# Two of ten one-hot lookup tables gathered in the first chunk, gather buffers for a whole chunk, and ids in a ring of single tables

## The chip, the cores and the metric

The kernel runs on one core of a Trainium2 chip, as one launch. The metric is the time of one execution on the device, in microseconds (us). The engines are TensorE (PE, matmuls and transposes into PSUM), VectorE (DVE), ScalarE (ACT), GpSimd (POOL, which here only issues the gathers) and SyncE (SP, which only issues DMAs). All DMAs run on the core's 16 DMA engines.

## What is computed

For 2048 samples, one row of 128 floats is looked up in each of 27 tables. The 27 rows of a sample are multiplied with each other, the 351 products below the diagonal and 16 dense values go through three layers.

```python
def reference(dense_ctx, ids, tbl_0, ..., tbl_26, W_top1, b_top1, W_top2, b_top2, W_top3):
    e = jnp.stack([tbl_0[ids[:, 0]], ..., tbl_26[ids[:, 26]]], axis=1)   # (2048, 27, 128)
    dot_products = jnp.einsum('bnd,bmd->bnm', e, e)
    r, c = np.tril_indices(27, k=-1)
    z = dot_products[:, c, r]                                            # (2048, 351)
    h = jnp.concatenate([z, dense_ctx], axis=1)                          # (2048, 367)
    h = jnp.maximum(h @ W_top1 + b_top1, 0.0)                            # 512
    h = jnp.maximum(h @ W_top2 + b_top2, 0.0)                            # 256
    return h @ W_top3
```

One table has 125000 rows, the others 12500, 1250 or 1000. All is float32.

## The kernel before

**Chunks.** The batch is cut into 8 chunks of 256 samples, each of two halves of 128. For a chunk, `emb` (two buffers, one for even and one for odd chunks) collects the 27 embeddings with the 128 dimensions on the partitions.

**Lookup tables.** Ten tables with 1000 rows (the lookup tables 0 to 9) are held in SBUF, 8 rows on each of 125 partitions, split in `table_hi` (ACT, L686) and `table_lo` (DVE, L736), whose sum is the table. A lookup is a product with a one-hot matrix. DVE makes the one-hots from the ids (L729): a *unit* is two one-hots of 256 columns, a table has four units, a chunk 40. PE multiplies each one-hot with the hi and the lo part (L488), 16 matmuls a table, and ACT copies the sum out (`copy_lookup`, L602). DVE runs up to four units ahead of PE (`UNIT_RING`).

**Gathers.** The other 17 tables are gathered by POOL with indirect DMAs of 128 rows (L443), one for each table and half: 34 a chunk, in ten groups (groups 0 to 4 fetch the first half with 4, 4, 3, 3 and 3 tables, groups 5 to 9 the second). A group lands in a buffer `rows[g]`, of which there are five, so group k of any chunk can be issued only when group k - 5 has been transposed (`transposed`, L439). PE transposes a group (L473), ACT copies it into `emb` (L596).

**Ids.** SP loads the ids of the lookup tables, broadcast to all partitions, in five parts of two tables each (L318, 256 KB). Part p of the next chunk is loaded when the units of part p have been made.

**Products and layers.** For each four groups of samples PE multiplies `emb` with itself (L505, 16 banks of 4 matmuls a chunk), ACT copies the result (L279), SP stores it to DRAM (L292) and loads it again in another order as `z` (L300, L303). The three layers are L522, L534 and L542.

**Order.** Each engine runs its instructions in program order, and the orders are written out by hand. In `first_order`, PE does chunk 0's 40 units and its groups 0 to 4. Then come, for each chunk c, `half_order(c, 1)`: units 0 to 23 of chunk c + 1, groups 5 to 9 of chunk c and the products of its first half; and `half_order(c + 1, 0)`: units 24 to 39 of chunk c + 1, its groups 0 to 4, the products of chunk c's second half, and from c = 1 on the layers of chunk c - 1. The products of chunk c wait for all copies into its `emb` (L500).

**The start.** SP's queue holds, in this order: index, table 0, ids, table 1, first layer's weights, table 2, ids, table 3, ids, index, and the remaining tables, each as soon as its staging place (one of four, in the second `emb` buffer) has been split (L377, L378), with the ids between them; after table 9 the ids of chunk 1 and the other weights. In chunk 0, DVE makes table k's `table_lo` and then its four units, in turn; ACT makes `table_hi` of table k + 2 before it copies table k's lookup (L703).

Of the kernel before, what the change touches and what calls it, by code (L numbers as in the profile page):

```python
# [14 lines left out]
P = 128  # L15
# [48 lines left out]
N_UNITS = N_LOOKUP * UNITS_PER_TABLE  # L64
UNIT_RING = 4

ID_PARTS = 5
TABLES_PER_PART = N_LOOKUP // ID_PARTS
UNITS_PER_PART = N_UNITS // ID_PARTS

LATE_PART = 4
# [45 lines left out]

def first_order():

    return merged(spread([("unit", 0, u) for u in range(N_UNITS)]), spread(gathers_of(0, 0), 0.05, 0.75))  # L120

# [24 lines left out]
def dlrm_tower(nc, dense_t, ids, lookup_ids, tables, w1, b1, w2, b2, w3, y_out):  # L146
# [6 lines left out]
    with ExitStack() as ctx:  # L153
# [14 lines left out]
        rows = [sbuf(f"rows{g}", [P, len(SLOTS[g]) * DIM]) for g in range(len(SLOTS))]  # L168
# [6 lines left out]
        ids_all = [sbuf(f"ids_all{part}", [P, TABLES_PER_PART, CHUNK], i32) for part in range(ID_PARTS)]  # L175
# [26 lines left out]

        usual = tower(z[:, :, :], h1_rest[:, :, :], h2_first[:, :])
# [18 lines left out]
        rows_in = [semaphore(f"rows_in{g}") for g in range(len(SLOTS))]  # L222
        transposed = semaphore("transposed")
        gather_out = semaphore("gather_out")
        ids_ready = [semaphore(f"ids_ready{part}") for part in range(ID_PARTS)]
# [26 lines left out]
        ROWS_FREE = len(SLOTS)  # L252
# [55 lines left out]
        def _(sp):  # L308
# [7 lines left out]
            def load_ids(c, part):  # L316
                src = lookup_ids[bass.ds(c, 1), part, :].rearrange("c b -> (c b)")
                sp.dma_start(ids_all[part][:, :, :].rearrange("p k b -> p (k b)"), src.partition_broadcast(P)  # L318
                             ).then_inc(ids_ready[part], 16)
# [71 lines left out]
            def next_chunk(c, p):  # L391
                prefetch_index(c + 2, p)
                for part in range(LATE_PART - 1):
                    prefetch_ids(c + 2, part)
                store_grams(c, p, 0)
                prefetch_ids(c + 2, LATE_PART - 1)

            def step(c, p):
                store_grams(c - 1, 1 - p, 1)
                for part in range(LATE_PART, ID_PARTS):  # L400
                    prefetch_ids(c + 1, part)
                load_z(c - 1, 1 - p)

                sp.wait_ge(z_ready, (c - 1) * Z_READS + DMA_FREE)
                next_chunk(c, p)
# [18 lines left out]
            for part in range(LATE_PART):  # L424
                sp.wait_ge(ids_ready[part], (N_CHUNKS + 1) * 16)
# [4 lines left out]
        def _(pool):  # L430
            def gathers(c, p, use):
# [4 lines left out]
                for k in range(N_GATHERS):  # L436
                    h, g = divmod(k, len(SLOTS))

                    pool.wait_ge(transposed, c * N_GATHERS + k + 1)  # L439
                    settle(pool)  # L440
                    for j, n in enumerate(SLOTS[g]):
                        f = ORDER[n]
                        pool.indirect_dma_start(  # L443
                            rows[g][:, j * DIM:(j + 1) * DIM], None, tables[f],
                            bass.IndirectOffsetOnAxis(index[p][:, h, f:f + 1], 0)).then_inc(rows_in[g], 16)
# [8 lines left out]
            with pool.Fori(0, N_CHUNKS // 2) as i:  # L454
                gathers(i * 2, 0, i)
                gathers(i * 2 + 1, 1, i)

        @block.tensor
        def _(pe):
# [5 lines left out]
            def gather(c, k):  # L465
# [3 lines left out]
                pe.wait_ge(rows_in[g], (c * HALVES + k // len(SLOTS) + 1) * 16 * len(SLOTS[g]))  # L469

                pe.wait_ge(gather_out, c * N_GATHERS + k + 1)
                for j in range(len(SLOTS[g])):
                    last = nc.tensor.transpose(gather_ps[k % GATHER_BANKS][:, j * P:(j + 1) * P],  # L473
                                               rows[g][:, j * DIM:(j + 1) * DIM], identity[:, :])
# [359 lines left out]
```

## Time and profile before

| | before |
|---|---|
| median of 3 runs | 398.02 us (397.71 to 398.24) |
| profiled execution, its own time | 399.84 us |
| its span | 397.7 us |
| instructions | 9233 |
| DMA traffic | 45.30 MB, 114 GB/s on average |

The profiled execution took 2.1 us more than its span. Busy time is the time in which an engine works on an instruction; issuing a DMA, waiting and branching are not counted, but for POOL, where an indirect DMA is work. The slices on the page are 40 equal parts of the span, some 10 us each. The waits name what ended an idle time last. A line number such as L488 is that of the kernel before.

### The profile page before, as it was taken

What the parts mean: (1) busy time and instruction counts of PE and PEld (TensorE: products, weight loads), DVE (VectorE), ACT (ScalarE), POOL (GpSimd) and SP (SyncE); (2) the same over time, 40 slices, a digit from 0 to 9 for tenths busy, and PEclk for the clock granted to TensorE, in tenths of its full rate; (3) what the DMA queues carried; (4) which work ended last, traced back from release to release, by engine and by line L of the source; (5) the groups of instructions that cost most, each with busy time, mean ns of one, the idle gap of its engine ahead of it and who ended that gap; (6) DMA issues with size and microseconds to landing.
All of it is one profiled execution on the core that took longest, in us unless ns stands there. A gap on an engine that the chain in (4) does not pass through costs nothing.

```text
span 397.7 us, 9233 instructions
## 1 busy us (share of the span) xinstructions
PE 364.3 (92%) x3024; PEld 348.0 (87%) x3024; DVE 229.8 (58%) x687; ACT 179.6 (45%) x382; POOL 262.1 (66%) x279
## 2 busy tenths in 40 slices
PE   0765799999999999999999999999999999998587
PEld 0665599999999999989998999989998999987555
DVE  2788987678762686448762776357653775211010
ACT  2344434544463445434454446344553446356223
POOL 5777737777777777777777777777777777740000
PEclk9889999999999999999999999999999999999889
DMA  7999641654375327532455317431564227422300
GB/s 179 231 229 239 177 107 54 161 115 130 74 179 119 92 55 169 121 98 70 118 130 117 91 53 192 102 112 53 137 127 104 89 66 180 91 79 40 62 12 1
DMA packets 69933, 45.30 MB, mean 114 GB/s; under 512 B 54854, under 2 KB 58310, under 8 KB 69911
## 3 DMA queue, kind: packets, MB, share of 16 engines
q1 hardware_dynamic: 59577, 26.86, 29.5%
q0 software_dynamic: 8704, 17.84, 17.0%
q10 hardware_dynamic: 1630, 0.31, 0.5%
q8 instruction: 12, 0.20, 0.2%
q14 instruction: 10, 0.08, 0.1%
HBM read 39.02 MB, written 5.98 MB: 113 GB/s over the span
## 4 chain that ended last, share of the span: by engine, by line
PE 83%; DMA 8%; DVE 3%; ACT 2%; SPq 2%; issue 1%; ACTq 1%
PE lookup_ps L488 34%; PE gram_ps L505 25%; PE layer_ps L522 8%; PE layer_ps L534 7%; PE gather_ps L473 7%; DMA emb<-tbl 6%; DVE one_hot L729 2%; PE layer_ps L542 2%; DVE table_lo L736 1%; DMA gram_dram<-gram 1%; SPq L369 1%; SPq L324 1%; ACT table_hi L686 1%; ACT z_hi L610 0%; ACT emb L596 0%
## 5 line engine op out<-in xcount | busy, mean ns | idle before, releaser
L443 POOL DMA_INDIRECT rows<-tbl,index x272 | 261.3, 961 | 90.7 <-issue 80.4
L729 DVE TENSOR_SCALAR one_hot<-ids_all,row_number 125x256 fp32r<-125x256 int32 x648 | 206.9, 380 | 106.6 <-PE lookup_ps L488 102.6
L488 PE MATMUL lookup_ps<-one_hot,table_hi 125*128 125x256 f32 x640 | 178.9, 310 | 21.2 <-DVE one_hot L729 20.2
L488 PE MATMUL lookup_ps<-one_hot,table_lo 125*128 125x256 f32 x640 | 162.1, 283 | 0.0
L488 PEld LDWEIGHTS lookup_ps<-one_hot,table_hi 125*128 125x128 f32 x640 | 123.4, 193 | 26.8 <-issue 21.5
L488 PEld LDWEIGHTS lookup_ps<-one_hot,table_lo 125*128 125x128 f32 x640 | 123.3, 193 | 0.2
L505 PE MATMUL gram_ps<-emb 128*108 128x108 f32 x1024 | 116.5, 258 | 1.5 <-issue 0.8
L505 PEld LDWEIGHTS gram_ps<-emb 128*108 128x108 f32 x1024 | 108.9, 174 | 2.2 <-ACT emb L596 1.0
L279 ACT COPY gram<-gram_ps 108x432 f32<-108x432 f32 x128 | 66.6, 520 | 88.5 <-PE gram_ps L505 84.4
L596 ACT ACTIVATE emb<-gather_ps 128x384 f32<-128x384 f32 (+1 forms) x80 | 42.8, 534 | 21.6 <-PE gather_ps L473 18.2
L473 PE MATMUL gather_ps<-identity,rows 128*128 128x128 f32 x272 | 43.5, 276 | 2.1 <-DMA rows<-tbl,index 1.5
L602 ACT ACTIVATE emb<-lookup_ps 128x256 f32<-128x256 f32 x80 | 30.7, 384 | 20.2 <-PE lookup_ps L488 20.2
L473 PEld LDWEIGHTS gather_ps<-identity,rows 128*128 128x128 f32 x272 | 32.1, 142 | 2.7 <-DMA rows<-tbl,index 1.7
L522 PE MATMUL layer_ps<-z_hi,w_hi 128*128 128x256 f32 (+2 forms) x96 | 27.4, 285 | 1.9 <-DVE z_lo L743 1.9
L522 PE MATMUL layer_ps<-z_lo,w_hi 128*128 128x256 f32 (+2 forms) x96 | 27.1, 283 | 0.0
L522 PE MATMUL layer_ps<-z_hi,w_lo 128*128 128x256 f32 (+2 forms) x96 | 27.1, 282 | 0.0
L534 PE MATMUL layer_ps<-z,w_sb 128*128 128x256 f32 x84 | 22.4, 406 | 4.3 <-ACT z L633 4.3
L534 PEld LDWEIGHTS layer_ps<-z,w_sb 128*128 128x128 f32 x84 | 16.7, 206 | 6.9 <-ACT z L633 4.5
L633 ACT ACTIVATE z<-layer_ps,b_sb 128x256 f32<-128x256 f32 x21 | 9.1, 473 | 27.9 <-PE layer_ps L522 20.7
L522 PEld LDWEIGHTS layer_ps<-z_hi,w_hi 128*128 128x128 f32 (+2 forms) x96 | 18.3, 191 | 2.4 <-issue 2.4
L686 ACT ACTIVATE table_hi<-emb 125x1024 fp32r<-125x1024 f32 x10 | 10.6, 1058 | 20.5 <-DMA emb<-tbl 20.5
L522 PEld LDWEIGHTS layer_ps<-z_lo,w_hi 128*128 128x128 f32 (+2 forms) x96 | 18.4, 192 | 0.0
(35 smaller groups left out, 105.6 us busy)
## 6 DMA issues: line engine op xcount, KB each, us to landing
ids_all<-lookup_ids SPq DMA_DIRECT2D x44, 256.0 KB, 4.0
gram_dram<-gram SPq DMA_DIRECT2D x62, 91.1 KB
emb<-tbl SPq DMA_DIRECT2D x10, 448.0 KB
rows<-tbl,index POOLq DMA_INDIRECT x272
z<-gram_dram SPq DMA_DIRECT2D x14, 117.0 KB
z<-gram_dram SPq DMA_DIRECT2D x7, 104.0 KB
emb<-w SPq DMA_DIRECT2D x3, 192.0 KB
emb<-tbl SPq DMA_DIRECT2D x10, 52.0 KB
```

Of the source, the lines that this page charges most:

```text
L279: nc.scalar.copy(gram[h][:, :, :, t:t + T_PER_BANK], src).then_inc(gram_out, 1)
L443: pool.indirect_dma_start(rows[g][:, j * DIM:(j + 1) * DIM], None, tables[f], bass.IndirectOffsetOnAxis(index[p][:, h, f:f + 1], 0)).then_ ...
L473: last = nc.tensor.transpose(gather_ps[k % GATHER_BANKS][:, j * P:(j + 1) * P], rows[g][:, j * DIM:(j + 1) * DIM], identity[:, :])
L488: last = nc.tensor.matmul(lookup_ps[k % LOOKUP_BANKS], table[:, k, row, :], one_hot[u % UNIT_RING][:, r, :], start=(row == 0 and table is ...
L505: last = nc.tensor.matmul(gram_ps[b % GRAM_BANKS][0:COLS, t * COLS:(t + 1) * COLS], group, group, start=True, stop=True)
L522: last = nc.tensor.matmul(layer_ps[bank][:, j * CHUNK:(j + 1) * CHUNK], w_half[0:K_ROWS[k], k, o * P:(o + 1) * P], z_half[0:K_ROWS[k], k, ...
L534: last = nc.tensor.matmul(layer_ps[o][:, 0:CHUNK], w2_sb[:, k, o * P:(o + 1) * P], to.h1[k], start=(k == 0), stop=(k == o1_tiles - 1))
L596: nc.scalar.activation(dst, src, ACT.Copy).then_inc(gather_out, 1)
L602: nc.scalar.activation(emb[p][:, :, len(GATHER) + k, :], src, ACT.Copy).then_inc(lookup_out, 1)
L633: last = nc.scalar.activation(to.h1[o], layer_ps[bank][:, j * CHUNK:(j + 1) * CHUNK], ACT.Relu, bias=b1_sb[:, o:o + 1])
L686: nc.scalar.activation(table_hi[:, k, :, :].rearrange("p r d -> p (r d)"), stage(k % STAGES), ACT.Copy).then_inc(table_hi_ready, 1)
L729: last = nc.vector.tensor_scalar(one_hot[u % UNIT_RING][:, r, :], table_ids, row_number[0:LOOKUP_PARTS, row:row + 1], None, ALU.is_equal)
```

## The change

It has three parts. (1) In chunk 0, the last two lookup tables (8 and 9) are not looked up by one-hots: `first_order` has 32 units, and POOL gathers the two tables' rows for both halves with four more indirect DMAs, issued between group 4 and group 5 of chunk 0, into `extra_rows`. PE transposes them at the end of `first_order` in the lookup banks, ACT copies them. The tables themselves are still loaded and split, and used from chunk 1 on. (2) There are ten `rows` buffers, so that a group waits for the same group of the chunk before. (3) The ids of one table are one load of 128 KB, into a ring of five; the ids of table k are loaded when the units of the table five places ahead in the ring have been made. To make room, the descriptor space of POOL's DMAs shrinks from 8192 to 4096 bytes a partition. SP's order changes: the loop loads the ids of tables 5 to 9 and of the chunk after's table 0 ahead of its index, those of tables 1 to 3 ahead of the store of the second half, that of table 4 behind it.

```diff
+FIRST_LOOKUP = N_LOOKUP - HALVES
+EXTRA = list(range(FEATURES - HALVES, FEATURES))
+FIRST_UNITS = FIRST_LOOKUP * UNITS_PER_TABLE
-ID_PARTS = 5
-TABLES_PER_PART = N_LOOKUP // ID_PARTS
+IDS_RING = N_LOOKUP // 2
...
 def first_order():
-    return merged(spread([("unit", 0, u) for u in range(N_UNITS)]), spread(gathers_of(0, 0), 0.05, 0.75))
+    order = merged(spread([("unit", 0, u) for u in range(FIRST_UNITS)]), spread(gathers_of(0, 0), 0.05, 0.85))
+    return order + [("extra", 0, h) for h in range(HALVES)]
...
-        rows = [sbuf(f"rows{g}", [P, len(SLOTS[g]) * DIM]) for g in range(len(SLOTS))]
+        rows = [sbuf(f"rows{k}", [P, len(SLOTS[k % len(SLOTS)]) * DIM]) for k in range(N_GATHERS)]
...
-        ids_all = [sbuf(f"ids_all{part}", [P, TABLES_PER_PART, CHUNK], i32) for part in range(ID_PARTS)]
+        ids_all = [sbuf(f"ids_all{i}", [P, CHUNK], i32) for i in range(IDS_RING)]
...
+        extra_rows = [h1_rest[:, 0, :], h2_first[:, :]]
...
-        ROWS_FREE = len(SLOTS)
+        ROWS_FREE = N_GATHERS
...
-            def prefetch_ids(c, part):
-                sp.wait_ge(unit_ready, (c - 1) * N_UNITS + (part + 1) * UNITS_PER_PART)
+            def prefetch_ids(c, k):
+                sp.wait_ge(unit_ready, units_before(c) + (k - IDS_RING + 1) * UNITS_PER_TABLE)
                 settle(sp)
-                load_ids(c, part)
+                load_ids(c, k)
...
-                if k - 1 < ID_PARTS:
+                if k < IDS_RING:
                     load_ids(0, k - 1)
-            for part in range(ID_PARTS):
-                prefetch_ids(1, part)
+                    load_ids(0, k)
+                elif k < FIRST_LOOKUP:
+                    prefetch_ids(0, k)
+            for k in range(IDS_RING):
+                used = k + IDS_RING if k + IDS_RING < FIRST_LOOKUP else k
+                sp.wait_ge(unit_ready, (used + 1) * UNITS_PER_TABLE)
+                load_ids(1, k)
...
             def next_chunk(c, p):
+                for k in range(IDS_RING, N_LOOKUP):
+                    prefetch_ids(c + 1, k)
+                prefetch_ids(c + 2, 0)
                 prefetch_index(c + 2, p)
-                for part in range(LATE_PART - 1):
-                    prefetch_ids(c + 2, part)
                 store_grams(c, p, 0)
-                prefetch_ids(c + 2, LATE_PART - 1)
             def step(c, p):
+                for k in range(1, IDS_RING - 1):
+                    prefetch_ids(c + 1, k)
                 store_grams(c - 1, 1 - p, 1)
-                for part in range(LATE_PART, ID_PARTS):
-                    prefetch_ids(c + 1, part)
+                prefetch_ids(c + 1, IDS_RING - 1)
                 load_z(c - 1, 1 - p)
...
+            def gather_extra(h):
+                for j, n in enumerate(EXTRA):
+                    pool.indirect_dma_start(
+                        extra_rows[h][:, j * DIM:(j + 1) * DIM], None, tables[ORDER[n]],
+                        bass.IndirectOffsetOnAxis(index[0][:, h, ORDER[n]:ORDER[n] + 1], 0)).then_inc(extra_in[h], 16)
...
+                    if k == len(SLOTS):
+                        for extra in extras:
+                            gather_extra(extra)
...
+            def extra(h):
+                pe.wait_ge(extra_in[h], 16 * len(EXTRA))
+                pe.wait_ge(lookup_out, FIRST_LOOKUP + h + 1)
+                for j in range(len(EXTRA)):
+                    last = nc.tensor.transpose(lookup_ps[h][:, j * P:(j + 1) * P],
+                                               extra_rows[h][:, j * DIM:(j + 1) * DIM], identity[:, :])
+                last.then_inc(extra_done, 1)
...
+            def copy_extra(h):
+                act.wait_ge(extra_done, h + 1)
+                dst = emb[0][:, h * HALF_LANE:(h + 1) * HALF_LANE, EXTRA[0]:EXTRA[-1] + 1, :]
+                src = lookup_ps[h].rearrange("d (f t s) -> d f t s", f=len(EXTRA), s=GROUP)
+                nc.scalar.activation(dst.rearrange("d t f s -> d f t s"), src, ACT.Copy).then_inc(lookup_out, 1)
...
                 table_low(k)
-                for u in range(k * UNITS_PER_TABLE, (k + 1) * UNITS_PER_TABLE):
-                    make_unit(0, u)
+                if k < FIRST_LOOKUP:
+                    for u in range(k * UNITS_PER_TABLE, (k + 1) * UNITS_PER_TABLE):
+                        make_unit(0, u)
...
-    nc = bacc.Bacc("TRN2", target_bir_lowering=False, num_devices=1, dynamic_dma_scratch_size=8192)
+    nc = bacc.Bacc("TRN2", target_bir_lowering=False, num_devices=1, dynamic_dma_scratch_size=4096)
```

## Rows read from the trace of the kernel before

**Rows 1.** The page: busy time, PE's tenths in 40 slices, the gathers' queue (packets, MB, share).

```profile
PE 364.3 (92%) x3024; PEld 348.0 (87%) x3024; DVE 229.8 (58%) x687; ACT 179.6 (45%) x382; POOL 262.1 (66%) x279
PE   0765799999999999999999999999999999998587
...
q0 software_dynamic: 8704, 17.84, 17.0%
```

**Rows 2.** Windows: PE, PEld, DVE, ACT, POOL busy, PE's clock, DMA share, GB/s.

```profile
35.00:40.00 5.00, 3.54 (x26) 3.26 (x27) 4.69 (x13) 2.79 (x5) 3.78 (x5) 1.00 1.02 232
...
45.00:50.00 5.00, 2.97 (x20) 2.27 (x18) 5.00 (x13) 0.77 (x2) 3.29 (x4) 1.00 0.37 116
```

**Rows 3.** Timeline of DVE: start us, us, instruction, idle time before it.

```profile
40.74 1.27 DVE L736 TENSOR_TENSOR table_lo<-emb,table_hi 125x1024 fp32r<-125x1024 f32 x1
41.94 2.64 DVE L729 TENSOR_SCALAR one_hot<-ids_all,row_number 125x256 fp32r<-125x256 int32 x8
...
49.44 5.86 DVE L729 TENSOR_SCALAR one_hot<-ids_all,row_number 125x256 fp32r<-125x256 int32 x22
```

**Rows 4.** Timeline of ACT: table_hi of tables 6 and 9.

```profile
36.06 1.06 ACT L686 ACTIVATE table_hi<-emb 125x1024 fp32r<-125x1024 f32 x1 [2.26 <-DMA emb<-tbl]
...
43.73 1.06 ACT L686 ACTIVATE table_hi<-emb 125x1024 fp32r<-125x1024 f32 x1 [0.77 <-DMA emb<-tbl]
```

**Rows 5.** Timeline of PE: first matmul of table 9, and of chunk 1.

```profile
50.19 0.36 PE L488 MATMUL lookup_ps<-one_hot,table_hi 125*128 125x256 f32 x1 [1.07 <-DVE one_hot L729]
...
52.29 0.36 PE L488 MATMUL lookup_ps<-one_hot,table_hi 125*128 125x256 f32 x1
```

**Rows 6.** Timeline of SP's queue: loads of tables 6 to 9, two each.

```profile
21.58 13.66 SPq L324 DMA_DIRECT2D emb<-tbl  x8
```

**Rows 7.** DMA queues of 0 to 60 us: packets, MB, share of 16 engines.

```profile
q1 hardware_dynamic: 4679, 9.08, 64.9%
q0 software_dynamic: 1184, 2.43, 17.2%
```

**Rows 8.** DMA queue 1 (SP's) of 50 to 60 us.

```profile
q1 hardware_dynamic: 1104, 0.79, 34.7%
```

**Rows 9.** Timeline of POOL: gathers 1, 34, 35, 76 and 272.

```profile
3.92 1.10 POOL L443 DMA_INDIRECT rows<-tbl,index  x1 [2.34 <-issue]
...
48.26 0.95 POOL L443 DMA_INDIRECT rows<-tbl,index  x1 [0.30 <-issue]
55.23 0.95 POOL L443 DMA_INDIRECT rows<-tbl,index  x1 [6.03 <-PE gather_ps L473]
...
106.86 0.95 POOL L443 DMA_INDIRECT rows<-tbl,index  x1 [0.30 <-issue]
...
352.64 0.95 POOL L443 DMA_INDIRECT rows<-tbl,index  x1 [0.30 <-issue]
```

**Rows 10.** POOL's waits, whole span: us in total, times, longest.

```profile
POOL rows L443 <- PE gather_ps L473: 10.3, 15, 6.0
```

**Rows 11.** Timeline of PE: transposes of groups (0,0), (1,6), (2,1), (2,6), (7,9).

```profile
16.15 0.89 PE L473 MATMUL gather_ps<-identity,rows 128*128 128x128 f32 x4 [1.51 <-DMA rows<-tbl,index]
...
93.00 0.60 PE L473 MATMUL gather_ps<-identity,rows 128*128 128x128 f32 x4
...
111.75 0.60 PE L473 MATMUL gather_ps<-identity,rows 128*128 128x128 f32 x4
...
136.91 0.60 PE L473 MATMUL gather_ps<-identity,rows 128*128 128x128 f32 x4
...
360.44 0.52 PE L473 MATMUL gather_ps<-identity,rows 128*128 128x128 f32 x3 [0.17 <-ACT emb L596]
```

**Rows 12.** Queue 0 (POOL's) in two windows, 57.0 to 57.4 and 355 to 362 us.

```profile
q0 software_dynamic: 25, 0.04, 40.1%
...
q0 software_dynamic: 9, 0.01, 0.3%
```

**Rows 13.** Timeline of SP's queue: last z load of a round.

```profile
134.27 0.48 SPq L303 DMA_DIRECT2D z<-gram_dram  x1
```

More of the change, by code:

```diff
@@ L221, in dlrm_tower @@
         index_ready = [semaphore(f"index_ready{p}") for p in range(2)]
-        rows_in = [semaphore(f"rows_in{g}") for g in range(len(SLOTS))]
+        rows_in = [semaphore(f"rows_in{k}") for k in range(N_GATHERS)]
         transposed = semaphore("transposed")
         gather_out = semaphore("gather_out")
-        ids_ready = [semaphore(f"ids_ready{part}") for part in range(ID_PARTS)]
+        extra_in = [semaphore(f"extra_in{h}") for h in range(HALVES)]
+        extra_done = semaphore("extra_done")
+        ids_ready = [semaphore(f"ids_ready{i}") for i in range(IDS_RING)]
         unit_ready = semaphore("unit_ready")
@@ L422, in _ @@
                 load_pairs(sp, 1, k, final, final_z_ready)
-            for part in range(LATE_PART):
-                sp.wait_ge(ids_ready[part], (N_CHUNKS + 1) * 16)
+            sp.wait_ge(ids_ready[0], ids_loads(N_CHUNKS, 0) * 16)
             sp.wait_ge(index_ready[N_CHUNKS % 2], (N_CHUNKS // 2 + 1) * 16)
@@ L430, in _, with gathers @@
         def _(pool):
-            def gathers(c, p, use):
+            def gather_extra(h):
[3 more added lines that the diff above has]
+                        bass.IndirectOffsetOnAxis(index[0][:, h, ORDER[n]:ORDER[n] + 1], 0)).then_inc(extra_in[h], 16)
+            def gathers(c, p, use, extras=()):
                 pool.wait_ge(index_ready[p], (use + 1) * 16)
@@ L443, in gathers @@
                         pool.indirect_dma_start(
-                            rows[g][:, j * DIM:(j + 1) * DIM], None, tables[f],
-                            bass.IndirectOffsetOnAxis(index[p][:, h, f:f + 1], 0)).then_inc(rows_in[g], 16)
+                            rows[k][:, j * DIM:(j + 1) * DIM], None, tables[f],
+                            bass.IndirectOffsetOnAxis(index[p][:, h, f:f + 1], 0)).then_inc(rows_in[k], 16)
             nc.gpsimd.iota(row_number_int[:, :], [[1, PART_ROWS]], base=0, channel_multiplier=PART_ROWS
@@ L453, in _ @@
                                     base=0, pattern=[[-1, P]], channel_multiplier=1).then_inc(consts_ready, 1)
-            with pool.Fori(0, N_CHUNKS // 2) as i:
-                gathers(i * 2, 0, i)
-                gathers(i * 2 + 1, 1, i)
+            gathers(0, 0, 0, range(HALVES))
+            gathers(1, 1, 0)
+            with pool.Fori(0, N_CHUNKS // 2 - 1) as i:
+                gathers(i * 2 + 2, 0, i + 1)
+                gathers(i * 2 + 3, 1, i + 1)
         @block.tensor
@@ L566, in _ @@
                     gather(c, k)
+                elif what == "extra":
+                    extra(k)
                 else:
-                    if c == 0 and k % UNITS_PER_TABLE == 0:
+                    if k % UNITS_PER_TABLE == 0:
                         pe.wait_ge(table_hi_ready, k // UNITS_PER_TABLE + 1)
@@ L700, in _ @@
                     copy_gather(c, c, k)
+                elif what == "extra":
+                    copy_extra(k)
                 elif part == UNITS_PER_TABLE - 1:
```

44 lines of the change are left out of this document (27 added, 17 removed).

## The prediction

> **What bounds the kernel now.** The page first: TensorE (PE) is busy 92% of the span, and its row of tenths shows a solid middle with two gaps, the first 50 us and the last 40 [rows 1]. So only two things can shorten the run: less PE work in the middle, or less idle time at the ends. The windows of 5 us say what the head waits for. Up to about 44 us the DMA engines are full (share 1.02, 232 GB/s), then they are not (0.37 in 45 to 50 us), and PE is still idle two fifths of the time, while VectorE (DVE) is busy 5.00 of 5.00 us [rows 2]. So the head has a DMA part and then a DVE part. The DVE timeline shows the second as a regular beat: a table_lo of 1.2 us, then the table's eight one-hots in 2.5 us, 3.75 us a table (40.74 to 48.24 us is two of them); from 49.44 on, 22 one-hots run without a table_lo between [rows 3]. PE needs about 2.1 us for a table's 16 matmuls (50.19 to 52.29 us for table 9) and so waits for each. At 52.29 us PE starts the first unit of chunk 1 [rows 5]; from there to about 350 us its tenths read 9 throughout [rows 1].
>
> The second view is GpSimd's (POOL), which issues the gathers, 34 DMAs a chunk, 272 in all, and is called 66% busy. That number misleads: behind every gather stand 0.3 us in which nothing is waited for, so one gather costs 1.255 us (from the 35th at 55.23 to the 272nd at 352.64 us, 297.41 / 237) [rows 9]. All its waits for PE together are 10.3 us, 6.03 of them in one wait ahead of the 35th gather [rows 9, 10]; what is left has at most 0.3 us a piece, which is the gap itself. So **POOL runs without a stop from 55 to 354 us**, 42.7 us a chunk against 43.9 us for PE (the same group of chunks 1 and 2 is transposed at 93.00 and 136.91 us [rows 11]). PE never waits for rows in the middle, but only by a margin, and the margin has to be read at each group of gathers.
>
> **The margin.** A gather has 32 packets (8704 / 272) [rows 1]. Of the 35th, issued at 55.23 us, 25 land between 57.0 and 57.4 us: 2.1 us from start to landed on a quiet DMA. Of the last, issued at 352.64 us into z loads, 9 packets land after 355.0 us: 2.4 to 2.9 us [rows 9, 12]. Group 1 of chunk 2 ends with the 76th gather, at 106.86 + 2.1 = 109.0 us, and PE transposes it at 111.75: margin 2.8 us, the smallest of the 80 groups. Group 6 of chunk 1 (59th gather, 55.23 + 24 x 1.255 = 85.4 us) has 5.4 us, the last group of all has 360.44 - 354.7 = 5.7 us [rows 9, 11].
>
> **The change part by part.**
>
> *Two tables leave chunk 0's lookup.* 16 one-hots go from DVE, 32 matmuls from PE. DVE was the late one here, so its time counts: 2 x 2.53 = 5.1 us. Both table_lo stay, and now stand in a row ahead of chunk 1's first one-hots. From the old 40.74 us: table_lo 7, one-hots 7 until 44.49, table_lo 8 and 9 until 46.9, one unit 0.65: chunk 1's first unit on PE at 47.5 instead of 52.29, 4.8 us sooner [rows 3, 5]. In their place stand 4 transposes (0.6 us, as each x4 in [rows 11]) and two ACT copies of 256 columns (table_hi's 1024 take 1.06 us [rows 4]), which run while DVE makes the two table_lo: hidden; without that cover 1.5 us.
>
> *Less id traffic ahead of the tables.* A table is 512 KB, an id load was 262 KB for two tables and is 131 KB for one. Ahead of table 6 stand 6 small loads instead of 5 large (-525 KB), ahead of table 9 8 instead of 5 (-262 KB). Over the first 60 us queue 1 moved 9.08 of 11.5 MB, so of 232 GB/s some 180 were its own [rows 2, 7]: table 6 lands 2.9 us sooner, table 9 1.45. That the queue and not the issue decides is seen on table 6: issued at 21.58, its table_hi starts at 36.06 us, as the data comes [rows 4, 6]. The DVE chain starts with table 6 and gains 2.4 (it must first end table 5); it is then caught by table 9: landed at 43.7 - 1.45 = 42.3, table_hi 1.06, table_lo 1.2, one unit 0.65: 45.2 us [rows 4]. DVE then feeds three units at 0.64 us where PE wants 0.48, 0.3 us lost. **PE starts chunk 1 some 4.8 to 7.1 us sooner; I take 6.7.** Do 1 KB rows per partition cost more than 2 KB ones? w2's 512 KB go in 1 KB rows, and in their window queue 1 takes 34.7% of 160 engine-us for 0.79 MB, 70 a MB; over the first 60 us, mostly 4 KB rows, 64.9% of 960 for 9.08 MB, 69 a MB [rows 7, 8]. No cost; if they did cost twice, table 9 would come 2.9 us later and the start would still gain some 4 us.
>
> The Trainium skill (DMA: Bandwidth & Descriptors, section Bandwidth) speaks against this part: it tells to batch DMAs to 1 MiB, and gives 138 GB/s for 64 KB against 341 for 1 MB. By the lower of these as an estimate, eight id loads of 131 KB would take 7.6 us instead of 4.5, and the start would gain 3 us less; the trace does not agree, since queued loads ran at 230 GB/s whatever their size.
>
> *Rows for a whole chunk.* What it removes is POOL's wait of 6.03 us ahead of the 35th gather; no other wait of over 0.3 us exists. *The extras* put 4 gathers in: 4 x 1.255 = 5.0 us. They are issued as 18th to 21st, from 26 to 32 us, and are wanted at 42 us; the worst latency, the first group's on full DMA (fourth gather at 3.92 + 3 x 1.3 = 7.8 us, transposed on landing at 16.15: 8.3 us), still fits [rows 9, 11]. Chunk 1's first gather, now the 39th, starts at 48.26 + 5 x 1.255 = 54.5 us instead of 55.23. **POOL gains 0.7 us, PE 6.7.** POOL's head ran at (48.26 - 3.92) / 33 = 1.34 a gather, 3.0 us over its later step; that excess may go to 0 or double, so POOL's shift lies between -2.3 and +3.7 us [rows 9].
>
> *What is late next.* The rows. Margins shrink by 6.0 us: PE begins to wait in chunk 1's second half (5.4 - 6.0) and has waited 6.0 - 2.8 = 3.2 us when it has passed group 1 of chunk 2. Behind that the margins grow again by 1.2 us a chunk, and the last group has 5.7 - 6.0 + 3.2 = 2.9 us. So the gain is not PE's 6.7 but **2.8 + 0.7 = 3.5 us**, set by POOL. The gathers now meet the gram stores, which PE times; with the 2.4 to 2.9 us of the last gather instead of 2.1 it is 3.2 to 2.7. I take 3.2.
>
> *Ids on SP.* 88 loads instead of 44, 0.35 us each, on a queue with long waits. The tightest is table 5's: behind the z loads (the last of one round leaves SP at 134.75 us [rows 13]); 4 us later it has landed, and DVE wants it when PE is at unit 16 of 24 in the half that starts at about 132 us, so near 146: 7 us of cover; if it is gone, each missing us costs one per chunk. The index load moves behind one id load, a half-chunk ahead of its use. *The smaller descriptor space* (8192 to 4096): no row shows POOL waiting for it; the nearest is the 3.0 us of excess at the head, so 0 to 3 us; 0 taken.
>
> **The sum.** Profiled execution 399.84 us (span 397.7 and 2.1 around it) - 3.2 = 396.6. That execution is 1.8 us above the median of the three, 398.02; against the median: **394.8 us**.
>
> **Rivals.**
> (a) *POOL does not limit*: its head runs without the excess, or rows land sooner. Then the whole 6.7 us come: 391.3. For it: the excess falls in the time of full DMA, which gets lighter. Against: it needs POOL's 0.7 to become 3.9. 10%.
> (b) *The start does not move*: table 9 still comes at 43.7 us or later and small id loads hold it up, or a gather is late in chunk 0 because DMA is full anyway. Group 3 is now wanted after 20 units instead of 22, at about 30 us; its last gather is the 14th, at 3.92 + 13 x 1.34 = 21.4 us, and 8.3 us of latency leave 0.3. Gain 0 to 1: 397 to 398. 8%.
> (c) *Slower*: POOL's gather gets dearer, by the halved descriptor space or by writing to more buffers. It decides when one costs more than 1.255 + 3.5 / 76 = 1.30 us; at 1.35 the 276th would be issued at 376 us where PE wants it at 358, and the end would move by 15 us or more. For it: POOL has 2.8 us of margin and none else. Against: gathers in flight were few after 55 us, one or two at 2.1 us each. 9%. The Trainium skill (DMA: Bandwidth & Descriptors, section SWDGE vs HWDGE vs iDMA) places those descriptors in rings in SBUF, 16 bytes each; as an estimate 4096 bytes hold 256 per engine, some 28 gathers, and no such wait would come.
> (d) *One-hots wait for ids* in the loop: 1 us a chunk takes the gain, 2 us end at 402. 5%.
>
> **The numbers.** The forecast (gain 1.2 to 5.5 us) has 68%, (a) 10, (b) 8, (c) 9, (d) 5. A measurement of this kernel tells 0.2% (0.8 us) from no change. Faster: forecast, (a), part of (b) and (d): 0.82; same 0.08; slower 0.10. The range takes in (a) whole and reaches up into (b), leaving out (c) and (d): 391.3 to 397.4.
>
> **What would show it.** PE's first unit of chunk 1 at 45 to 46 us; the extras' transposes near 43; POOL without a wait of over 1 us in 4 to 355 us and its 39th gather at 54 to 55; PE waiting for rows between 80 and 110 us, 2 to 4 us in all, where there was nothing. If PE shows no such waits, the margin was misread; if POOL's step is over 1.26 us, (c); if DVE waits for ids after 60 us, (d).

## The result and the profile after

| | before | after |
|---|---|---|
| median of the comparison, 8 runs each | 397.52 us (396.27 to 398.24) | 411.36 us (410.11 to 412.33) |
| profiled execution, its span | 399.84, 397.7 us | 410.60, 408.8 us |
| instructions | 9233 | 9299 |
| DMA traffic | 45.30 MB | 44.47 MB |

The ratio is 1.0348, 95% interval 1.0327 to 1.0368: **the changed kernel is 13.8 us slower**, where 3.2 us of gain had been forecast. In the changed kernel the one-hot line is L792 (before: L729), table_lo L799, the lookup matmuls L526, the transposes of a group L511, those of the extras L538, the gathers L479, and DVE's loop over pairs of chunks L842.

The page of the kernel after, parts 1, 2 and 3:

```profile
PE 368.0 (90%) x2996; PEld 350.5 (86%) x2996; DVE 223.9 (55%) x671; ACT 179.8 (44%) x382; POOL 265.7 (65%) x283
PE   1577799999999999959999999959999999998587
...
PEclk9999899999999999989999999988999999999879
...
GB/s 166 229 236 222 178 87 109 112 133 126 136 103 84 123 114 103 96 108 85 124 103 88 128 104 112 107 105 79 103 114 101 123 89 102 70 39 37 49 24 0
...
q0 software_dynamic: 8832, 18.11, 17.5%
...
q14 instruction: 20, 0.16, 0.1%
```

Beside [rows 1], PE's first five slices are a little fuller (15777 against 07657). But the solid middle has two new holes, a 5 in the 18th slice (about 174 to 184 us) and one in the 27th (266 to 276 us), each with a dip in PE's clock beside it. What stands idle there is not a buffer or a transfer. DVE's waits between 60 and 350 us, of after (engine, line, releaser: us in total, times, longest):

```profile
DVE one_hot L792 <- PE lookup_ps L526: 93.9, 120, 4.2
DVE one_hot L792 <- issue: 15.7, 8, 6.3
```

and of before:

```profile
DVE one_hot L729 <- PE lookup_ps L488: 100.9, 118, 4.2
...
DVE one_hot L729 <- issue: 1.7, 7, 0.6
```

"issue" is time in which the profile shows nothing that the engine waited for. It went from 1.7 to 15.7 us, nearly all in two pieces of 5.99 and 6.32 us. DVE's timeline after, around both:

```profile
172.92 0.65 DVE L792 TENSOR_SCALAR one_hot<-ids_all,row_number 125x256 fp32r<-125x256 int32 x2 [1.28 <-PE lookup_ps L526]
179.56 3.78 DVE L792 TENSOR_SCALAR one_hot<-ids_all,row_number 125x256 fp32r<-125x256 int32 x12 [5.99 <-issue]
...
273.97 3.67 DVE L792 TENSOR_SCALAR one_hot<-ids_all,row_number 125x256 fp32r<-125x256 int32 x12 [6.32 <-issue]
```

The same place before has eight one-hots in one run:

```profile
175.26 2.43 DVE L729 TENSOR_SCALAR one_hot<-ids_all,row_number 125x256 fp32r<-125x256 int32 x8 [1.28 <-PE lookup_ps L488]
```

The chain that ended last, after, 170 to 186 us (start us, us, what), says where in the program the gap lies:

```profile
173.24 0.34 DVE one_hot L792
173.57 2.79 issue
176.37 0.10 DVEq L842
176.46 2.99 issue
179.45 0.05 DVEq L788
179.50 0.06 issue
179.56 0.12 DVE one_hot L792
...
180.23 1.87 PE lookup_ps L526 x8
```

L842 is the loop statement, L788 the wait of the first unit in its body. So DVE stands 2.8 us ahead of the branch and 3.0 us behind it. The loop has three iterations, hence two back edges (jumps from its last instruction to its first); the second shows 2.71 and 3.41 us. In the same 16 us queue 14, one of the two DMA queues that bring instructions, moved four packets of 8 KB; over the run it moved 20, against 10 before. (The other, queue 8, moved 12 in both kernels.)

What it costs on PE: four units of lead are soon used up, then PE idles 4.25 us to 180.23 us and 4.57 us to 274.64 us, and then works on at half clock. Windows of after (columns as in [rows 2]):

```profile
180.00:182.00 2.00, 1.77 (x9) 1.64 (x10) 2.00 (x7) 0.00 (x0) 1.67 (x2) 0.74 0.24 70
182.00:184.00 2.00, 2.00 (x12) 2.00 (x11) 1.34 (x5) 0.42 (x1) 1.41 (x2) 0.50 0.28 70
184.00:186.00 2.00, 2.00 (x20) 2.00 (x19) 1.39 (x4) 1.07 (x3) 1.43 (x2) 0.91 0.47 94
```

The whole difference adds up by PE's transposes. Group (3,5), that is group 5 of chunk 3, came 2.33 us sooner than before (176.47 to 174.14), (3,6) 3.98 us later, (5,5) still 3.98 later, (5,6) 11.12, and the last group 11.25 (360.44 to 371.69). So one edge costs 6.3 us, the other 7.1, and 2.3 us are all that was left of the gain. The sum, 11.1, is the difference of the two spans (408.8 - 397.7). The medians differ by 2.7 us more, mostly since the profile of before is a late one of its kernel (399.84 against a median of 397.52), and that of after an early one (410.60 against 411.36).

The head, after. DVE:

```profile
17.59 2.43 DVE L792 TENSOR_SCALAR one_hot<-ids_all,row_number 125x256 fp32r<-125x256 int32 x8 [5.01 <-DMA ids_all<-lookup_ids]
...
44.16 2.40 DVE L799 TENSOR_TENSOR table_lo<-emb,table_hi 125x1024 fp32r<-125x1024 f32 x2
46.49 1.79 DVE L792 TENSOR_SCALAR one_hot<-ids_all,row_number 125x256 fp32r<-125x256 int32 x6
```

PE:

```profile
44.87 0.38 PE L538 MATMUL lookup_ps<-identity,h_rest 128*128 128x128 f32 x2
45.60 0.41 PE L538 MATMUL lookup_ps<-identity,h_first 128*128 128x128 f32 x2 [0.35 <-ACT emb L656]
47.24 0.35 PE L526 MATMUL lookup_ps<-one_hot,table_hi 125*128 125x256 f32 x1 [1.23 <-DVE one_hot L792]
```

The two table_lo in a row, the extras beside them and chunk 1's first unit are as predicted in form. New is DVE's wait of 5.01 us for the ids of table 1, which before came in one load with those of table 0 and now stand in SP's queue behind table 2.

### The profile page after: what moved, and what is told of

Its sections match the earlier page's. It is cut to its first block, busy times and chain, and to the rows that moved or that the text cites. A ratio compares the mean times of both kernels' runs of the same rounds, so it can differ in the third digit from the quotient of the medians.

```text
span 408.8 us, 9299 instructions
## 1 busy us (share of the span) xinstructions
PE 368.0 (90%) x2996; PEld 350.5 (86%) x2996; DVE 223.9 (55%) x671; ACT 179.8 (44%) x382; POOL 265.7 (65%) x283
## 2 busy tenths in 40 slices
DMA packets 75111, 44.47 MB, mean 109 GB/s; under 512 B 55478, under 2 KB 69046, under 8 KB 75079
## 4 chain that ended last, share of the span: by engine, by line
PE 72%; DVE 6%; POOL 6%; issue 6%; DMA 5%; ACT 1%; SPq 1%; ACTq 1%; DVEq 0%; POOLq 0%
PE lookup_ps L526 29%; PE gram_ps L553 21%; PE layer_ps L570 7%; PE layer_ps L582 7%; POOL rows L479 6%; PE gather_ps L511 6%; DVE one_hot L792 4%; DMA ids_all<-lookup_ids 2%; DVE table_lo L799 2%; PE layer_ps L590 2%; DMA gram_dram<-gram 1%; DMA rows<-tbl,index 1%; SPq L388 1%; SPq L343 1%; DVE w_lo L831 0%
## 5 line engine op out<-in xcount | busy, mean ns | idle before, releaser
L479 POOL DMA_INDIRECT rows<-tbl,index x272 | 261.2, 960 | 84.8 <-issue 82.7
L792 DVE TENSOR_SCALAR one_hot<-ids_all,row_number 125x256 fp32r<-125x256 int32 x632 | 201.4, 378 | 128.3 <-PE lookup_ps L526 106.4
L526 PE MATMUL lookup_ps<-one_hot,table_hi 125*128 125x256 f32 x624 | 178.3, 315 | 25.4 <-DVE one_hot L792 25.4
L526 PE MATMUL lookup_ps<-one_hot,table_lo 125*128 125x256 f32 x624 | 161.4, 287 | 0.0
L526 PEld LDWEIGHTS lookup_ps<-one_hot,table_hi 125*128 125x128 f32 x624 | 123.0, 197 | 31.4 <-issue 14.3
L526 PEld LDWEIGHTS lookup_ps<-one_hot,table_lo 125*128 125x128 f32 x624 | 123.1, 197 | 0.2
L553 PE MATMUL gram_ps<-emb 128*108 128x108 f32 x1024 | 118.3, 261 | 1.5 <-issue 0.8
L553 PEld LDWEIGHTS gram_ps<-emb 128*108 128x108 f32 x1024 | 110.8, 177 | 2.2 <-ACT emb L650 1.0
L511 PE MATMUL gather_ps<-identity,rows 128*128 128x128 f32 x272 | 44.4, 280 | 5.0 <-DMA rows<-tbl,index 4.4
L511 PEld LDWEIGHTS gather_ps<-identity,rows 128*128 128x128 f32 x272 | 32.7, 145 | 6.1 <-DMA rows<-tbl,index 5.1
L570 PEld LDWEIGHTS layer_ps<-z_hi,w_lo 128*128 128x128 f32 (+2 forms) x96 | 18.3, 191 | 0.0
```

The costliest lines, as they stand in the source:

```text
L479: pool.indirect_dma_start(rows[k][:, j * DIM:(j + 1) * DIM], None, tables[f], bass.IndirectOffsetOnAxis(index[p][:, h, f:f + 1], 0)).then_ ...
L526: last = nc.tensor.matmul(lookup_ps[k % LOOKUP_BANKS], table[:, k, row, :], one_hot[u % UNIT_RING][:, r, :], start=(row == 0 and table is ...
L553: last = nc.tensor.matmul(gram_ps[b % GRAM_BANKS][0:COLS, t * COLS:(t + 1) * COLS], group, group, start=True, stop=True)
L570: last = nc.tensor.matmul(layer_ps[bank][:, j * CHUNK:(j + 1) * CHUNK], w_half[0:K_ROWS[k], k, o * P:(o + 1) * P], z_half[0:K_ROWS[k], k, ...
L792: last = nc.vector.tensor_scalar(one_hot[u % UNIT_RING][:, r, :], table_ids, row_number[0:LOOKUP_PARTS, row:row + 1], None, ALU.is_equal)
```

## The experiments

Two questions: what makes the back edge late (experiments 1 to 5), and where the head's gain would have gone without it (6 to 10). Medians of before on the same chip were 397.65 to 398.30 us. Five kernels have one run each and no interval: a_pad8, a_pad4, b_less8, b_less8_len2 and b_len2. There the gaps in the trace decide, and the times only agree with them. In the expectations a page is a block of 256 instructions (see 5), and theory F is that the back edge waits for instructions.

**1. DVE's loop of one chunk for each iteration**, in the changed kernel (a_dve1) and in the kernel before (b_dve1). The same instructions run; the loop's code is half as long.

```diff
-            with dve.Fori(0, N_CHUNKS // 2 - 1) as i:
-                run(i * 2, loop_steps)
+            with dve.Fori(0, N_CHUNKS - 2) as i:
+                run(i, half_order(1, 1) + half_order(2, 0))
```

> The changed kernel, but DVE's loop has one chunk per iteration (6 iterations of about 130 instructions instead of 3 of 259). Nothing else changes. Theory F (instruction fetch at the back edge of DVE's loop): the two gaps of 6.0 and 6.3 us on DVE, and with them PE's idle time of 4.3 and 4.6 us and the half clock behind it, vanish; PE's time from group 1 of chunk 2 to the end falls by 13.4 us, total near 411.4 - 13.4 = 398.0 of the changed kernel's state, that is 2 to 3 us below the kernel before, 394.5 to 396. Rival I (the id ring, or id waits in the loop) and rival D (POOL's halved descriptor space): the time stays at 410 to 412, since both are still in.

> The kernel before, with the same edit of DVE's loop (one chunk per iteration). Theory F: nothing to win, the kernel before had no gap of over 0.6 us on DVE that waits for nothing; 397 to 398. If shorter loops were faster in themselves, it would be below 396.

Measured: a_dve1 397.91 us, ratio to before 0.9997 (0.9973 to 1.0021); b_dve1 397.22, ratio 0.9983 (0.9955 to 1.0012). No gap is left on DVE (issue 2.5 us in all, at most 0.6). So the 13.8 us all hang on DVE's loop. But a_dve1 had been expected at 394.5 to 396 us and came later: **without the slow loop the change is worth nothing**, and that is the second question.

**2. Already satisfied waits ahead of the loop**, on semaphores that have long been reached. They assemble to 8 instructions (a_pad8) or 4 (a_pad4, range(8)).

```diff
             run(0, first_steps)
+            for n in range(16):
+                dve.wait_ge(row_number_ready, 1)
```

> The changed kernel with 16 waits on a semaphore that has long been reached (8 instructions) ahead of DVE's loop. The loop's body then starts at DVE's instruction 199, as in the kernel before (191 in the changed one), and keeps its 259 instructions (before: 257). If the place of the loop in the program decides whether the fetch is late: no gap at the back edges, about 397 us. If its length of 259 decides: both gaps stay, about 411 us.

> The changed kernel with four DVE instructions (eight satisfied waits) ahead of its loop: it starts at 195, between the slow 191 and the fast 199. No theory says on which side it falls; it narrows where the line lies. Either about 398 or about 411, nothing between.

Measured: 398.13 and 396.73 us. No gap, though the body of the loop is the changed kernel's. Moving it by four instructions ends the slowdown.

**3. Place without length**: before, with eight one-hots of chunk 0 fewer ahead of the loop (b_less8), so that in chunk 0 tables 1 and 2 are looked up in part with stale one-hots.

```diff
-                for r in range(UNIT_ROWS):
+                for r in range(1 if isinstance(c, int) and c == 0 and 4 <= u < 12 else UNIT_ROWS):
```

> The kernel before, with eight DVE instructions fewer ahead of its loop (in chunk 0, the second one-hot of units 4 to 11 is left out, so tables 1 and 2 use stale one-hots there and chunk 0's outputs are not the reference's). The loop is untouched (257 instructions) but starts at DVE's instruction 191, as in the changed kernel, not 199. Theory F by place: two gaps of about 6 us on DVE that wait for nothing appear at 170 to 180 and 260 to 275 us, and the time goes to 409 to 411. If it takes 259 instructions as well: no gap, 395 to 398.

Measured: 396.18 us, no gap. The loop starts where the changed kernel's does, and the edge is fast: the place of the start alone is not enough.

**4. Place and length, and length alone**: the kernel before with four satisfied waits in the loop (two instructions), once on top of 3 (b_less8_len2), once alone (b_len2).

```diff
                 run(i * 2, loop_steps)
+                for n in range(4):
+                    dve.wait_ge(row_number_ready, 1)
```

> The kernel before, with eight one-hot operations of chunk 0 left out ahead of VectorE's loop (so part of the output isn't computed) and four already satisfied waits added in the loop, which assemble to two more instructions. The loop now stands at instructions 191 to 449, as in the changed kernel, and touches three pages of 256. Page theory: two gaps of about 6 us on VectorE with no releaser, at the two back edges, and about 13 us more than the same kernel without the waits (396.2): 407 to 411 us; the instruction queue moves about 20 packets. Rival, something of the change itself (the ring, the extra gathers, the ten buffers) is needed: no gap, 396 to 397 us, 10 or 11 packets.

> The kernel before with the same four satisfied waits in VectorE's loop and nothing left out: instructions 199 to 457, as long as the changed kernel's loop but eight later, so it touches two pages. Page theory: no gap, as before, 397 to 398 us. Rival, the length of 259 or the waits themselves make the back edge late: two gaps and about 410 us.

Measured: **410.66 us** and 398.71 us. b_less8_len2 has no part of the change in it, and has the changed kernel's slowdown. Its waits between 60 and 350 us, its page, its DVE timeline:

```profile
DVE one_hot L729 <- issue: 15.5, 5, 6.9
```

```profile
q14 instruction: 20, 0.16, 0.1%
```

```profile
179.82 3.68 DVE L729 TENSOR_SCALAR one_hot<-ids_all,row_number 125x256 fp32r<-125x256 int32 x12 [6.78 <-issue]
...
274.65 3.40 DVE L729 TENSOR_SCALAR one_hot<-ids_all,row_number 125x256 fp32r<-125x256 int32 x12 [6.95 <-issue]
```

b_len2, equally long, eight instructions later:

```profile
DVE one_hot L729 <- issue: 5.6, 5, 1.4
```

```profile
q14 instruction: 10, 0.08, 0.1%
```

**5. The positions together.** DVE's instructions counted from 0 in the assembled program; the packets are those of queue 14:

| kernel | loop, first to last | length | packets | gaps |
|---|---|---|---|---|
| before | 199 to 455 | 257 | 10 | none |
| after | 191 to 449 | 259 | 20 | 5.99, 6.32 us |
| a_pad4 | 195 to 453 | 259 | 11 | none |
| a_pad8 | 199 to 457 | 259 | 11 | none |
| b_less8 | 191 to 447 | 257 | 10 | none |
| b_less8_len2 | 191 to 449 | 259 | 20 | 6.78, 6.95 us |
| b_len2 | 199 to 457 | 259 | 10 | none |
| one_loop2 (below) | 200 to 458 | 259 | 10 | none |

One reading fits all eight: instructions are held in blocks of 256, two at a time, and a block begins at B. Only a loop that starts ahead of B and has an instruction at B + 256 or later touches three blocks. Of the two slow kernels, start 191 asks for B of at least 192, and end 449 for at most 193; with either, every fast loop stays inside two blocks, b_less8's by one or two instructions. Why a block begins there, and not at a multiple of 256 of this count, stays open; the blocks themselves are inferred from the eight loops and not seen in a trace. The Trainium skill (Runtime: NRT & Kernel Launch, section Instruction fetch mechanics) gives the rule: most engines hold 512 instructions in two blocks of 256, read ahead in sequence, and a taken branch to one that is not held must wait for a DMA. By that rule, the trace agrees: at the changed kernel's edges stand two waits of 2.71 to 3.41 us one after the other, with four packets of 8 KB, which is two blocks at the 16 KiB that the Trainium skill gives for one.

**6. Ids of table 1 ahead of table 1's load**, on top of a_dve1 (a_ids1).

```diff
+            load_ids(0, 1)
...
-                    load_ids(0, k - 1)
+                    load_ids(0, k)
```

> As a_dve1, and the ids of table 1 are loaded ahead of table 1 instead of behind table 2. DVE's wait of 5.0 us for them at 12.6 us goes, the one-hots of table 7 and PE's start of chunk 1 (47.2 us) come 2 to 4 us sooner. Theory P (POOL's stream of gathers then decides): the total stays within 0.5 us of a_dve1, and PE waits 2 to 4 us more for rows between 80 and 115 us. Rival (POOL has slack left): the total falls by the same 2 to 4 us.

Measured: 398.37 us, ratio 0.9993 (0.9956 to 1.0029). DVE's wait for ids is gone, but PE starts chunk 1 at 45.94 us, only 0.7 us ahead of a_dve1 (46.62), and runs at a clock of 0.50 from 47 to 49 us where a_dve1 has 1.00, so that it reaches group (0,5) at 48.50 us, behind a_dve1's 48.28. PE then waits for rows at the same group, until 109.60 us (a_dve1: 109.00). Both kernels are held by the rows; what an earlier start alone would buy, this run does not show.

**7. Where a_dve1's head start goes.** Groups on PE in b_dve1 and a_dve1, which differ by the change alone:

| group transposed | b_dve1 | a_dve1 | sooner by |
|---|---|---|---|
| (1,0) | 71.82 | 67.85 | 3.97 |
| (2,0) | 106.77 | 102.79 | 3.98 |
| (2,1) | 110.18 | 109.00 | 1.18 |
| (2,2) | 114.35 | 114.82 | -0.47 |

PE of a_dve1:

```profile
102.79 0.66 PE L511 MATMUL gather_ps<-identity,rows 128*128 128x128 f32 x4
109.00 0.66 PE L511 MATMUL gather_ps<-identity,rows 128*128 128x128 f32 x4 [2.59 <-DMA rows<-tbl,index]
114.82 0.49 PE L511 MATMUL gather_ps<-identity,rows 128*128 128x128 f32 x3
```

The four microseconds are given back within 12: 2.8 between (2,0) and (2,1), waiting for rows, and 1.65 behind it, at half clock. The window of 110 to 114 us in a_dve1 and, below, in b_dve1:

```profile
110.00:114.00 4.00, 4.00 (x26) 4.00 (x25) 1.04 (x3) 1.65 (x4) 3.05 (x4) 0.57 0.20 53
```

```profile
110.00:114.00 4.00, 4.00 (x40) 4.00 (x40) 2.43 (x7) 2.67 (x6) 2.83 (x3) 1.00 0.82 187
```

Why POOL has gained so little by then: in b_dve1, a usual run, its wait ahead of the 35th gather is 3.98 us, not the 6.03 of [rows 9]:

```profile
53.56 0.95 POOL L443 DMA_INDIRECT rows<-tbl,index  x1 [3.98 <-PE gather_ps L473]
```

a_dve1's 39th gather, which fetches the same rows, starts at 53.31 us. So the four extra gathers (5.0 us) cost all that the ten buffers gave back, and POOL is 0.25 us ahead; at the last gather (351.46 against 351.07) it is behind.

**8. One part at a time**, with the loop of one chunk: five rows buffers with the extras (x_rows5); ten buffers and the ring without the extras (n_rows); and that with table 1's ids early (n_ids1).

```diff
-        rows = [sbuf(f"rows{k}", [P, len(SLOTS[k % len(SLOTS)]) * DIM]) for k in range(N_GATHERS)]
+        rows = [sbuf(f"rows{g}", [P, len(SLOTS[g]) * DIM]) for g in range(len(SLOTS))]
```

```diff
-FIRST_LOOKUP = N_LOOKUP - HALVES
+FIRST_LOOKUP = N_LOOKUP
...
-            gathers(0, 0, 0, range(HALVES))
+            gathers(0, 0, 0)
```

> As a_dve1 (the change, DVE's loop one chunk per iteration), but with the five rows buffers of the kernel before: the part 'rows for a whole chunk' undone alone. Theory: with the four extra gathers in between, POOL reaches chunk 1's first group at 52 to 54 us, after group 5 of chunk 0 has been transposed (48.3 us in a_dve1), so the five buffers stop it no more: POOL's waits for PE under 1 us, same time as a_dve1 (397.9 within 0.6). Rival (the ten buffers carry part of the gain): POOL stands still for 2 us or more before 60 us and the total rises by as much, to 400.

> As a_dve1, but all ten tables of chunk 0 are looked up by one-hots and no extra gather exists: the part 'two tables gathered' undone alone; ten rows buffers and the id ring stay. Theory: POOL runs without its 6 us wait and is 5 to 6 us earlier from chunk 1 on, PE starts chunk 1 at 51 to 52 us and never waits for rows: the gain of POOL is of no use, 397.5 to 398.5, as before. Rival (the gathers and not PE's start hold the head back in the kernel before too): below 396.

> As n_rows (no extra gathers, ten rows buffers, id ring, DVE's loop one chunk per iteration), with the ids of table 1 loaded ahead of table 1 as in a_ids1. n_rows was 2 us slower than the kernel before. Theory: that came from the ring's second id load behind table 2 (DVE's wait of 4.5 us for ids); here it is gone: 397.5 to 398.3. Rival (smaller id loads or the order of the loop cost it): still 399.5 to 400.

Measured: x_rows5 397.35 us, ratio 1.0001 (0.9979 to 1.0022); n_rows 400.01, 1.0072 (1.0049 to 1.0095); n_ids1 397.12, 0.9981 (0.9959 to 1.0002). Beside the extras the ten buffers do nothing, since PE passes the groups early enough and POOL never waits over 0.3 us. Without the extras they free POOL (76th gather at 98.23 us in n_rows) and nobody is waiting. n_rows had been expected as fast as before and missed; the ring's order costs it 2.9 us (n_rows less n_ids1, on two chips; 3.6 by their ratios to before). DVE in n_rows, then in n_ids1:

```profile
17.54 2.64 DVE L792 TENSOR_SCALAR one_hot<-ids_all,row_number 125x256 fp32r<-125x256 int32 x8 [4.54 <-DMA ids_all<-lookup_ids]
```

```profile
12.31 2.52 DVE L792 TENSOR_SCALAR one_hot<-ids_all,row_number 125x256 fp32r<-125x256 int32 x8
```

**9. Fewer gathers for POOL.** One table gathered in chunk 0 instead of two (one), with one-chunk loops; the same with the loop of two chunks as it was (one_loop2); and a_ids1 with four gathers of chunk 1 left out (pool4b), so that those rows keep chunk 0's data: 5.0 us less for POOL ahead of group (2,1), and the same work for PE.

```diff
-FIRST_LOOKUP = N_LOOKUP - HALVES
-EXTRA = list(range(FEATURES - HALVES, FEATURES))
+FIRST_LOOKUP = N_LOOKUP - 1
+EXTRA = [FEATURES - 1]
```

```diff
+                        if j == 3 and isinstance(c, int) and c == 1:
+                            continue
```

> As a_ids1, but only one table (the last) is gathered in chunk 0, with two extra gathers instead of four; its two transposes go where its lookup would be. Theory P (the later of two streams decides): POOL is 2.5 us earlier than in a_ids1, PE's start of chunk 1 some 2.5 us later, at about 49.5 us, and the two meet without a wait of over 1 us at group 1 of chunk 2, so also without the half clock behind it; 395 to 396.5, 2 us below a_ids1 and the kernel before. Rival (a fixed loss in the change outside these streams): 398, as a_ids1.

> As a_ids1, but the fourth gather of groups 0, 1, 5 and 6 of chunk 1 is left out (those rows then hold the data of chunk 0, the outputs of chunk 1 are not the reference's): 5.0 us less work for POOL ahead of group 1 of chunk 2, PE's work is unchanged. Theory P: PE's wait of 4.1 us for rows at 105 to 109 us, and the half clock behind it (1.6 us), vanish; total 5 us or so below a_ids1, 392 to 394. Rival (the wait is a chance of the DMA traffic there, not POOL's rate): the total stays at 398.

> One table gathered in the first chunk, two gathers fewer in all, ids of table 1 ahead of table 1, and VectorE's loop as the kernel before has it, of two chunks for each iteration; it stands at 200 to 458. Page theory: no gap, and the time of the same kernel with a loop of one chunk, 395 us, ratio to before 0.990 to 0.996. Rival, a loop of 259 instructions is late anywhere: two gaps of 6 us and about 407 us.

Measured: one 395.15 us, ratio **0.9937 (0.9912 to 0.9963)**; pool4b 394.22, 0.9924 (0.9893 to 0.9954); one_loop2 394.23, **0.9917 (0.9886 to 0.9948)**. With two gathers fewer, PE starts chunk 1 at 46.75 us (one_loop2) and meets its rows in time; groups (2,0) to (2,2) in one_loop2:

```profile
102.99 0.60 PE L511 MATMUL gather_ps<-identity,rows 128*128 128x128 f32 x4
...
106.40 0.60 PE L511 MATMUL gather_ps<-identity,rows 128*128 128x128 f32 x4
...
110.57 0.50 PE L511 MATMUL gather_ps<-identity,rows 128*128 128x128 f32 x3
```

No wait, 3.8 us ahead of b_dve1 at all three; the span is 3.1 us shorter (392.5 against 395.6). Both versions beat both kernels. pool4b starts chunk 1 at 44.59 us, 2.5 sooner than one, and its wait for rows at (2,1) is 0.21 us; its median is 0.9 us lower, less than the spread of either (391.52 to 396.09, and 392.32 to 395.76).

**10. The kernel before with one table gathered and nothing else of the change** (b_one): five buffers, two-table id loads, 8192 bytes, a loop of one chunk.

```diff
+FIRST_UNITS = N_UNITS - UNITS_PER_TABLE
...
+    order = merged(spread([("unit", 0, u) for u in range(FIRST_UNITS)]), spread(gathers_of(0, 0), 0.05, 0.85))
+    return order + [("extra", 0, 0)]
```

> The kernel before with one thing taken from the change: one table (the last) gathered in chunk 0 with two extra gathers. Five rows buffers, the ids in two-table parts and the descriptor space of 8192 bytes are those of before; DVE's loop has one chunk per iteration. Theory: what helps in 'one' is only the shorter lookup of chunk 0, fitted to POOL's margin; ring and ten buffers give nothing: 394 to 396, as 'one' (395.2). Rival (the ring is needed for the gain): 397 to 398.

Measured: 396.81 us, ratio 0.9977 (0.9960 to 0.9994), faster than before but short of one, and above the 394 to 396 that were expected. Its last gather starts at 350.38 us, one's at 347.65 (one_loop2's at 348.52), and PE waits 1.84 us for rows at (2,1). Most of that wait is the landing: group (2,1)'s last gather is issued at 103.63 us and its rows are there at 109.50, 5.9 us later, where one_loop2's, issued at 102.76, are there before PE comes at 106.40. b_one and one differ in buffers, id loads and descriptor space together. Which of them moves POOL or the landing stays open; x_rows5 speaks against the buffers alone.

## Why the prediction was wrong

**The step that failed** is a sentence of the first part, "from there to about 350 us its tenths read 9 throughout", carried over unchanged. The forecast treated PE's middle as work that only shifts, and priced the removed one-hots at 5.1 us of gain. It never asked what eight instructions fewer ahead of a loop (199 to 191), and a body two longer, do to the place of the loop in the program. The runs showed that they put two waits of 5.99 and 6.32 us on DVE at the loop's back edges, worth 6.3 and 7.1 us of PE's time in a middle where the forecast had none. None of the rivals had it: the slower one, (c), was a dearer gather, and POOL's step is 1.256 us ((351.62 - 54.06) / 237), as before. The ten packets of the instruction queue were on the page of before and were not read.

**The head.** Predicted 45 to 46 us for chunk 1's first unit, measured 47.24: 5.1 us sooner than [rows 5], not 6.7. The term "Less id traffic ahead of the tables", worth 1.9 us, was mis-sized: what the smaller loads freed, their order took. DVE stood 5.0 us for table 1's ids, until 17.6 us, and was then 5.00 of 5.00 us busy in every window from 20 to 50 us, so table 9's arrival never decided. With the ids early (a_ids1) the start was 45.94. The extras' transposes stood at 44.9 and 45.6 us, not near 43.

**The margin.** That rows would hold PE at group 1 of chunk 2 was right: the changed kernel waits there 0.40 us (its PE came later: group (1,0) at 70.01 us against 67.85 in a_dve1, behind a clock of 0.78 in 45 to 50 us where a_dve1 had 1.00), a_dve1 2.59, a_ids1 2.57, where 3.2 had been forecast. POOL's 39th gather was expected at 54.5 and came at 54.06. But the gain of **"2.8 + 0.7 = 3.5 us" was not there, and the larger error is the 2.8**. It gave the 76th gather the 2.1 us of the 35th, which landed on a quiet DMA: rows at 109.0 us, PE at 111.75. Queue 0 of the kernel before, from 0 to 110.0 us:

```profile
q0 software_dynamic: 2429, 4.99, 18.0%
```

The first 76 gathers are 76 x 32 = 2432 packets, so at least three of them had not begun at 110.0. In the trace the group's semaphore gets its last count at 110.47 us, 3.6 us after the issue: the margin was 1.3 us, and in b_dve1 1.1 (109.07, PE at 110.18). Nor was it the smallest of the 80: the next group, (2,2), was complete at 115.60 and transposed at 115.92. The gather that a_dve1 waits for takes as long, from its issue at 105.05 us to PE's start at 109.00:

```profile
105.05 0.94 POOL L479 DMA_INDIRECT rows<-tbl,index  x1 [0.30 <-issue]
```

What else is on the DMA there are id loads and, in a_dve1, the gram stores that SP issues from 101.08 us on; which of them holds the rows back is not isolated. The 0.7 was wrong too: it was taken against an execution whose PE reached group (0,5) at 53.83 us, where b_dve1 reaches it at 52.15. In b_dve1, and in b_less8 and b_len2, POOL's wait was 4.0 us, less than the 5.0 of the extras, and a_dve1's POOL is 0.2 us ahead of b_dve1's at that group (105.05 against 105.26). So the gain at (2,1) is 1.1 + 0.2 less 0.1 for the landing, the 1.2 us of experiment 7, and not 3.2.

**The clock** had no term. Behind the 2.6 us wait a_dve1's PE ran at 0.57 for 4 us and lost 1.65 us, more than was left of the gain.

**Rightly priced**: the smaller id loads moved no slower, the loop's ids on SP were never late (the 5.0 us in the head are DVE's only wait for ids), and neither 4096 bytes of descriptor space nor ten buffers changed POOL's step. Rival (b), 397 to 398 us, is what the change would have given with another place of DVE's loop, but for other reasons than (b) named. The single-table id loads cost nothing by their size: with them in the queue the changed kernel moved 229 and 236 GB/s in its second and third slice, before 231 and 229. By the rule on batching of the Trainium skill (DMA: Bandwidth & Descriptors, section Bandwidth), which the forecast weighed, they would have been slower; the trace does not agree.

## What to carry to other kernels

Adding or removing instructions ahead of a hardware loop is an edit of the loop. When an engine's loop body is near 256 instructions, work out which blocks of 256 it touches before costing anything else, and look in the trace for idle time put down to issue at the loop's line and for more packets in the instruction queue; a shorter body, or a few satisfied waits ahead of it, settled it here.

A resource that runs without a stop gives an absolute time. Compare it with several executions of the kernel, read how long its transfers take to land at the place where the margin is tightest and not where the DMA is quiet, and before speeding up what leads to it, take work from it: here one gathered table is worth about 3 us and two are worth nothing.

## What the hardware showed that was not expected

- A back edge of a loop that, by the reading of experiment 5, touches three blocks of instructions costs DVE 6.0 to 7.0 us, in two waits of 2.7 to 3.6 us in turn (the changed kernel and b_less8_len2). PE with its lead of four units idles 4.25 and 4.57 us in the changed kernel; with the clock that follows, one edge costs that run 6.3 or 7.1 us.
- POOL's pace says little of when rows are there. Its step is 1.256 us throughout, but from the issue of a group's last gather to its last semaphore count it takes 2.4 to 5.1 us in the kernel before, from chunk 1 on, and 5.8 us at group (2,1) of b_one.
- A few us of PE idling cost more than themselves: the granted clock fell to 0.50 (1.2 GHz) in 182 to 184 us behind the gap of 4.25 us, and to 0.57 on average for 4 us behind a wait of 2.6 us.
- The same code reached group (0,5) at 53.83 us in one execution and at 52.15 in another kernel with the same head. POOL's largest wait changed by 2.05 us with it.
